# One chunk instead of eight for the merge of nodes that cross tile ends

### What does this kernel compute?

```python
kj = k[src] + e
alpha = jnp.einsum('ehc,ehc->eh', q[dst], kj) / jnp.sqrt(jnp.float32(C))
amax = jax.ops.segment_max(alpha, dst, num_segments=n)
ea = jnp.exp(alpha - amax[dst])
denom = jax.ops.segment_sum(ea, dst, num_segments=n)
alpha = ea / (denom[dst] + 1e-16)
msg = (v[src] + e) * alpha[:, :, None]
out = jax.ops.segment_sum(msg, dst, num_segments=n)
```

### What was edited?

A partition now holds RUN = 7 neighbouring tiles, so that all 832 last rows are in one chunk on 119 partitions. Within a partition, maxima are spread by two scans over (head, tile) and the rows are added along the tiles of a node by six chained multiply-adds. Over partitions, the keys and maxima of each partition's first and last tile are transposed, two scans over 256 end entries spread the maxima, and one product with a mask (same key, earlier partition) gives the sum that comes in from earlier partitions, added to the tiles of the first tile's node. The names of the next two tiles' first edges come as two small inputs in the needed layout. Nothing is gathered from extra_d. Only the last crossing of each node is scattered, in seven scatters, one for each tile position; the other rows have an index out of bounds. The engines' programs, cut:

```diff
+RUN = -(-TILES // P)
...
-    MR = 104
-    MC = TILES // MR
...
+    FULL, REST = TILES // RUN, TILES % RUN
+    row = carve(RUN, ROW)
...
         @block.sync
...
+            eng.wait_ge(zeroed, 1)
+            last_rows = part_d.rearrange("(t e) w -> t e w", e=P)[:, P - 1, :]
+            eng.dma_start(row[0:FULL], last_rows[0:FULL * RUN].rearrange("(p c) w -> p c w", c=RUN)).then_inc(rows_in, 16)
+            eng.dma_start(row[FULL:FULL + 1, 0:REST],
+                          last_rows[FULL * RUN:TILES].rearrange("(p c) w -> p c w", c=REST)).then_inc(rows_in, 16)
+            eng.dma_start(nxt.bitcast(I32), nexts[0]).then_inc(rows_in, 16)
+            eng.dma_start(nxt2.bitcast(I32), nexts[1]).then_inc(rows_in, 16)
...
         @block.gpsimd
...
-                eng.indirect_dma_start(ext[0:MR], None, extra_d, bass.IndirectOffsetOnAxis(
-                    from_i[0:MR].bitcast(I32), 0), bounds_check=NP - 1, oob_is_err=False).then_inc(ext_in, 16)
+            eng.memset(row.rearrange("p c w -> p (c w)"), 0.0).then_inc(zeroed, 1)
...
+            for c in range(RUN):
                 hold(eng, res_ready, c + 1, passed)
...
+                eng.indirect_dma_start(extra_d, bass.IndirectOffsetOnAxis(to_i[:, c:c + 1].bitcast(I32), 0),
+                                       row[:, c], None, bounds_check=NP - 1, oob_is_err=False).then_inc(res_out, 16)
+            eng.wait_ge(res_out, 16 * RUN)
...
         @block.tensor
...
+            hold(eng, summed, 1, passed)
+            eng.matmul(Sum[:, 0:MSG], carry_of, row[:, RUN - 1, 0:MSG], start=True, stop=True).then_inc(carried, 1)
...
         @block.vector
...
+            link(eng.tensor_tensor(linked[:, 1:], key[:, 1:], key[:, 0:RUN - 1], ALU.is_equal))
...
+            link(eng.tensor_tensor_scan(flat(left), keep[:, 0:H * RUN], flat(peaks), -BIG, ALU.add, ALU.max))
+            eng.tensor_tensor_scan(flat(top)[:, ::-1], keep[:, 1:][:, ::-1], flat(left)[:, ::-1], -BIG,
+                                   ALU.add, ALU.max).then_inc(ends_ready, 1)
...
+            link(eng.tensor_tensor_scan(ends_left[0:H], ends_keep[0:H, 0:2 * P], ends[0:H], -BIG, ALU.add, ALU.max))
+            eng.tensor_tensor_scan(ends_max[0:H, ::-1], ends_keep[0:H, 1:][:, ::-1], ends_left[0:H, ::-1], -BIG,
+                                   ALU.add, ALU.max).then_inc(full_ready, 1)
...
+            eng.tensor_tensor(gap, peaks, top, ALU.subtract).then_inc(gaps, 1)
+            eng.wait_ge(weights, 1)
...
+            eng.tensor_tensor(row[:, :, 0:D].rearrange("p c (h d) -> p c h d", h=H),
+                              row[:, :, 0:D].rearrange("p c (h d) -> p c h d", h=H),
+                              w.rearrange("p c (h o) -> p c h o", o=1).to_broadcast([P, RUN, H, C]), ALU.mult)
...
+            for c in range(1, RUN):
+                last = eng.scalar_tensor_tensor(row[:, c, 0:MSG], row[:, c - 1, 0:MSG], linked[:, c:c + 1],
+                                                row[:, c, 0:MSG], ALU.mult, ALU.add)
+                if c < RUN - 1:
+                    link(last)
+            last.then_inc(summed, 1)
...
+            eng.wait_ge(carried, 1)
...
+            for c in range(RUN):
+                eng.scalar_tensor_tensor(row[:, c, 0:MSG], Sum[:, 0:MSG], of_head[:, c:c + 1], row[:, c, 0:MSG],
+                                         ALU.mult, ALU.add).then_inc(res_ready, 1)
```

More of the change, by code:

```diff
@@ L39 @@
 ROW = MSG + H + 1
+RUN = -(-TILES // P)
+PEAK, NAME = slice(MSG, MSG + H), MSG + H
 HALVES = 2
@@ L104, in heads, with build @@
     return ap.rearrange("p (h c) -> p h c", h=H)
-def build(nc, x, dst, src_cols, dst_cols, prev_cols, edge_cols, L0_gnn_Wq, L0_gnn_bq, L0_gnn_Wk, L0_gnn_bk, L0_gnn_Wv, L0_gnn_bv,
+def build(nc, x, dst, src_cols, dst_cols, prev_cols, edge_cols, next_cols, next2_cols, L0_gnn_Wq, L0_gnn_bq, L0_gnn_Wk, L0_gnn_bk, L0_gnn_Wv, L0_gnn_bv,
           L0_gnn_We, L0_gnn_Ws, L0_gnn_bs, L0_mix_Wq, L0_mix_bq, L0_mix_Wk, L0_mix_bk, L0_mix_Wv, L0_mix_bv,
@@ L168, in build @@
                       kv_d, q_d, xn_d, xs_d, x1_d, part_d, slot_d)
-        stage(merge, ident, Carve(arena, ARENA), dst, part_d, extra_d)
+        stage(merge, ident, Carve(arena, ARENA), (next_cols, next2_cols), part_d, extra_d)
         stage(experts, ident, eps, node_f, last_i, Carve(arena, ARENA), part_d, extra_d, x1_d,
@@ L584, in edges_and_mix @@
     rank_f, first_f, name_f = tables
-    PEAK, NAME = slice(MSG, MSG + H), MSG + H
     E_ps, U, S, M = wide, psum[4:6], psum[6], psum[7]
@@ L1163, in _, with merge @@
             drive(eng, step)
-def merge(nc, sem, psum, ident, carve, dst, part_d, extra_d):
-    MR = 104
-    MC = TILES // MR
-    assert MR * MC == TILES
+def merge(nc, sem, psum, ident, carve, nexts, part_d, extra_d):
     FAR = 100000.0
[L1172 to L1179, removed]
-    passed = sem("mg_passed")
[L1182 to L1257, removed]
@@ new lines, in merge @@
+    FULL, REST = TILES // RUN, TILES % RUN
+    row = carve(RUN, ROW)
+    nxt, nxt2, own_i = carve(RUN), carve(RUN), carve(RUN)
+    own, over, goes_on, key, to_f, to_i = (carve(RUN) for _ in range(6))
+    linked, of_head, of_tail, no_head, no_tail = (carve(RUN) for _ in range(5))
+    peaks, left, top, gap, weight = (carve(H, RUN) for _ in range(5))
+    keep = carve(H * RUN + 1)
+    cand = carve(2, H, RUN)
+    before, carry_of = carve(P), carve(P)
+    ends, ends_max = carve(2 * P), carve(2 * P)
@@ new lines, in merge @@
+    ends_left, ends_keep = carve(2 * P), carve(2 * P + 1)
+    end_keys = carve(2 * P)
+    K, S, B, Sum = psum[0], psum[1], psum[2], psum[3]
+    passed = sem("mg_passed")
+    zeroed, made, rows_in, chain = sem("mg_zeroed"), sem("mg_made"), sem("mg_rows_in"), sem("mg_dve")
+    keys_made, keysT, ends_ready, endsT = sem("mg_keys"), sem("mg_keysT"), sem("mg_ends"), sem("mg_endsT")
+    full_ready, fullT, gaps, weights = sem("mg_full"), sem("mg_fullT"), sem("mg_gaps"), sem("mg_weights")
+    summed, carried, index_made, res_ready, res_out = (sem(n) for n in (
+        "mg_summed", "mg_carried", "mg_index", "mg_res", "mg_out"))
@@ L1259, in merge, with by_head, each_head @@
+    def by_head(ap):
+        return ap.rearrange("p c h -> p h c")
+    def each_head(ap):
+        return ap.rearrange("p (o c) -> p o c", o=1).to_broadcast([P, H, RUN])
     with nc.Block() as block:
@@ L1261, in _ @@
         def _(eng):
[L1262 to L1273, removed]
@@ L1275, in _ @@
-            drive(eng, chunk)
+            eng.wait_ge(zeroed, 1)
[4 more added lines that the diff above has]
+            eng.dma_start(nxt.bitcast(I32), nexts[0]).then_inc(rows_in, 16)
@@ L1277, in _ @@
+            eng.dma_start(nxt2.bitcast(I32), nexts[1]).then_inc(rows_in, 16)
         @block.gpsimd
         def _(eng):
-            for b in range(2):
-                eng.memset(prev_of[b].bitcast(I32), -1).then_inc(made, 1)
+            eng.memset(row.rearrange("p c w -> p (c w)"), 0.0).then_inc(zeroed, 1)
             eng.memset(keep, -BIG).then_inc(made, 1)
-            eng.iota(own1_i.bitcast(I32), pattern=[[0, 1]], base=1, channel_multiplier=1).then_inc(own_made, 1)
-            eng.wait_ge(own_made, 1)
@@ L1284, in _ @@
[L1284 to L1289, removed]
-                eng.indirect_dma_start(ext[0:MR], None, extra_d, bass.IndirectOffsetOnAxis(
-                    from_i[0:MR].bitcast(I32), 0), bounds_check=NP - 1, oob_is_err=False).then_inc(ext_in, 16)
+            eng.memset(ends_keep, -BIG).then_inc(made, 1)
@@ new lines, in _ @@
+            eng.memset(before, 1.0).then_inc(zeroed, 1)
+            eng.iota(own_i.bitcast(I32), pattern=[[1, RUN]], base=1, channel_multiplier=RUN).then_inc(zeroed, 1)
+            eng.wait_ge(zeroed, 3)
+            eng.tensor_copy(own, own_i.bitcast(I32)).then_inc(made, 1)
+            eng.affine_select(out=before, in_=before, compare_op=ALU.is_gt, fill=0.0, base=0, pattern=[[1, P]],
+                              channel_multiplier=-1).then_inc(made, 1)
+            hold(eng, index_made, 1, passed)
@@ L1299, in _ @@
+            eng.wait_ge(res_out, 16 * RUN)
         @block.tensor
         def _(eng):
[L1301 to L1308, removed]
-                hold(eng, scaled, 2 * c + 2, passed)
-                eng.matmul(Sum[0:MR, 0:MSG], same[0:MR], row[0:MR, 0:MSG], start=True, stop=True).then_inc(sum_ps, 1)
@@ L1312, in _ @@
-            drive(eng, chunk)
+            hold(eng, keys_made, 1, passed)
+            for n, c in enumerate((0, RUN - 1)):
+                mm = eng.transpose(K[:, n * P:(n + 1) * P], key[:, c:c + 1].to_broadcast([P, P]), ident[:])
+            mm.then_inc(keysT, 1)
+            hold(eng, ends_ready, 1, passed)
+            for n, c in enumerate((0, RUN - 1)):
+                mm = eng.transpose(S[0:H, n * P:(n + 1) * P], top[:, :, c], ident[:])
+            mm.then_inc(endsT, 1)
+            hold(eng, full_ready, 1, passed)
@@ L1314, in _ @@
+            for n in range(2):
+                mm = eng.transpose(B[:, n * H:(n + 1) * H],
```

(88 more changed lines are left out.)

### What did one profiled run look like?

How to read it: one execution, slowest core, us unless ns; L and a number is a source line. 1 busy time by engine, 2 the same in 40 slices (tenths; PEclk the granted TensorE clock), 3 DMA queues, 4 the chain that set the end, 5 groups by cost and what they waited for, 6 DMA issues and landing times. The chain is left out here.

```text
span 3444.3 us, 52301 instructions
## 1 busy us (share of the span) xinstructions
PE 2625.0 (76%) x12692; PEld 2044.7 (59%) x12693; DVE 2539.1 (74%) x5371; ACT 1281.1 (37%) x2908; POOL 2016.1 (59%) x2072
## 2 busy tenths in 40 slices
PE   6999588888888889888888888988610070399992
PEld 2444466677667677777677676776400060399991
DVE  5888588888888888888888888888735761244444
ACT  3555044444444444444444444444200120144440
POOL 1222677777777777777777777777514407433330
PEclk8999799999999999999999999999855555699996
DMA  7444789999988999998988999999714304322226
GB/s 197 134 135 135 245 268 280 289 279 282 285 273 273 278 276 285 285 286 275 282 272 272 280 288 282 277 285 282 211 42 131 107 0 174 119 71 70 71 72 235
DMA packets 391631, 738.91 MB, mean 215 GB/s; under 512 B 55215, under 2 KB 274011, under 8 KB 378156
## 3 DMA queue, kind: packets, MB, share of 16 engines
q1 hardware_dynamic: 249356, 352.63, 35.2%
q0 software_dynamic: 120928, 365.60, 32.2%
q10 hardware_dynamic: 21312, 20.29, 1.8%
HBM read 528.29 MB, written 211.02 MB: 215 GB/s over the span
## 5 line engine op out<-in xcount | busy, mean ns | idle before, releaser
L716 POOL DMA_INDIRECT arena<-q_d,arena x832 | 804.0, 966 | 253.4 <-issue 244.6
L714 POOL DMA_INDIRECT arena<-kv_d,arena x832 | 803.0, 965 | 254.6 <-issue 240.6
L793 PE MATMUL banks<-arena 128*128 128x256 f32 x3328 | 792.2, 390 | 48.5 <-DMA arena<-in_edge_cols 30.2
L793 PEld LDWEIGHTS banks<-arena 128*128 128x128 f32 x3328 | 648.9, 198 | 144.7 <-issue 23.6
L819 PE MATMUL banks<-arena 128*128 128x273 f32 x1664 | 516.9, 440 | 45.6 <-ACT arena L926 30.9
L926 ACT ACTIVATE arena<-banks 128x273 f32<-128x273 f32 x832 | 321.5, 398 | 264.7 <-PE banks L819 247.0
L819 PEld LDWEIGHTS banks<-arena 128*128 128x128 f32 x1664 | 301.2, 205 | 198.4 <-ACT arena L926 143.9
L1048 DVE TENSOR_TENSOR arena<-arena,banks 128x1024 f32<-128x1024 f32 x208 | 252.7, 1215 | 146.7 <-DMA arena<-q_d,arena 138.2
L1534 POOL DMA_INDIRECT y_d<-arena x105 | 127.8, 1217 | 279.1 <-DVE arena L1845 201.8
L349 PE MATMUL banks<-arena 128*128 128x512 f32 x588 | 267.5, 605 | 12.8 <-issue 5.8
L1050 DVE TENSOR_TENSOR banks<-arena,banks 128x1024 f32<-128x1024 f32 x208 | 255.5, 1228 | 7.2
(11 more groups left out here) (263 smaller groups left out, 4035.3 us busy)
## 6 DMA issues: line engine op xcount, KB each, us to landing
part_d<-arena SPq DMA_DIRECT2D x104, 1092.0 KB, 8.6
arena<-in_edge_cols SPq DMA_DIRECT2D x104, 1024.0 KB
slot_d<-arena SPq DMA_DIRECT2D x105, 136.0 KB
arena<-slot_d SPq DMA_DIRECT2D x105, 136.0 KB
arena<-kv_d,arena POOLq DMA_INDIRECT x832
arena<-q_d,arena POOLq DMA_INDIRECT x832
kv_d<-arena SPq DMA_DIRECT2D x49, 256.0 KB, 2.0
arena<-y_d SPq DMA_DIRECT2D x7, 1792.0 KB, 10.4
```

What stands on the lines that cost most here:

```text
L714: eng.indirect_dma_start(kv[b][:, t], None, kv_d, bass.IndirectOffsetOnAxis(src_c[b][:, t:t + 1].bitcast(I32), 0)).then_inc(done, 16)
L716: eng.indirect_dma_start(q[b][:, t], None, q_d, bass.IndirectOffsetOnAxis(dst_c[b][:, t:t + 1].bitcast(I32), 0)).then_inc(done, 16)
L793: mm = eng.matmul(E_ps[h][:, t * D:(t + 1) * D], ea[b][:, c, e:e + P], we[:, c], start=c == 0, stop=c == KD - 1)
```

### How fast was the old version?

| what | value |
|---|---|
| time, median of 3 runs | 3440.77 us (3437.43 to 3444.68) |
| the profiled execution's own time | 3446.13 us |
| its span | 3444.3 us |
| mean granted TensorE clock | 0.883 of full speed |
| PE, DVE, ACT, POOL busy | 76%, 74%, 37%, 59% of the span |

### What was predicted before the run?

Latency, not an engine, was taken to bound merge, the stage changed. Its terms (clearing, load, operations, scatters) summed to about 41 us against 95.7, so some 55 us go: 3385 us expected, between 3373 and 3397.

### Faster or slower?

The kernel now needs 1.5% less time.

The kernel now takes 3391.43 us, the median of 4 runs (3389.39 to 3394.01), against 3442.43 us (3437.43 to 3444.68) for the kernel before on the same chip (the three runs above and one more): a ratio of 0.9854, with a 95% interval of 0.9837 to 0.9871. That is 51 us less, of which the merge itself gives 43. The profiled execution took 3389.53 us, with a span of 3387.6 us.

What follows compares the result with a forecast made beforehand.

Steps and rivals of the forecast that it cites:

- the one chain: Merge: one round instead of eight and no gather from extra_d; about 41 us in all, against 95.7 us.
- The chain on VectorE: Merge's operations: small dependent operations about 7 us, product, adds, copies, scans and turns between engines; some 18 us.
- the scatters: End of merge: seven at 1.31 us each, not waiting for one another, the last needing 5.0 us; 13 us.
- The product over 1792 elements: In merge's VectorE operations: at most 7 x 0.42 us.
- Two terms of the 18 us: In merge's operations: 2.5 us for five copies and scans of 256 elements, about 3 us for turns to TensorE and ScalarE.
- Clearing the rows: Start of merge: 1911 elements a partition, between 2 and 3.6 us.
- The feared case: Merge's seven scatters each take a full round of 11 us, 77 us instead of 9; about 3454 us; slower: chance 0.01.
- The load: Merge's load: 3.7 us as for the first chunk, and 3.1 us more for 908 KB at 291 GB/s.
- That only merge would move: Behind merge's barrier nothing changes: the expert stage starts at the same half clock with the same loads; some 55 us go.
- the 41 forecast: Whole merge after the change: clearing, load, operations and scatters sum to about 41 us, against 95.7 us before.

### Why was the prediction right, and which of its steps were not?

The forecast was 3385 us with a range of 3373 to 3397; 3391.43 us was measured, 51 us less than the 3442.43 us before.

**The main cause of the gain is that the merge runs once instead of eight times, with no round through memory.** Merge fell from 95.7 to 53.1 us. The two parts were measured apart: with eight chunks but no gather of extra_d and no wait for the scatter before it, which leaves out the carry from chunk to chunk, merge took 65.1 us. So 31 of the 43 us are the round through memory (the gather, the scatter and the waits for both), and 12 are the chain of small operations done once (28 us) less what the new load lost (16 us). The prediction said that latency and not an engine sets this stage, and that the one chain has a single round in place of eight and no gather; that holds.

**The chain on VectorE and the scatters were priced rightly.** Some 18 us, and 1 us more until the first scatter, were forecast for the operations; 16.5 us were measured. The product over 1792 elements took 2.03 us, under its bound of 2.9. Two terms of the 18 us had no row behind them (2.5 us for copies and scans, 3 us for the turns to other engines), so what the 16.5 us bear out is their sum with the others. Clearing the rows took 1.7 us, a little under its bounds of 2 and 3.6. The scatters were to follow at 1.31 us without waiting for one another, with 13 us to the next stage; they followed at 1.30 us, with 11.8 us. The feared case, seven full rounds of 11 us, did not occur.

**The load was mis-sized by 16 us.** The sum took 6.8 us for it: the first chunk's 3.7 us, and 3.1 us more at 291 GB/s, the rate at which the next stage's loads move. It took 23.0 us at about 46 GB/s, the DMA engines busy for 0.14 of their time, some 2 of 16. The step that failed was to take the rate of other loads for one of 118 partitions. With the load cut into 112 and 6 partitions the wait was 7.4 us, merge 37.4 us and the kernel 3380.14 us (0.9804 of the kernel before), so the forecast's term was about right for a load over all engines (258 GB/s). With the three small loads issued first, the large one still took 22.5 us; the small load whose issue had lasted 15.65 us was issued in 0.80 us and had only stood behind it.

**That only merge would move was wrong too, the other way.** The prediction gave no term to the stages around merge. The stage of the edges ahead of it became about 10 us shorter between the two profiled executions: GpSimd's 1664 gathers set its length, and each took 960 ns on average where it had taken 966. It depends on the program's text and not on merge's work, which runs later: with one unused gather added to the one-chunk merge, while GpSimd waits there anyway, the gathers ahead took 963 ns on average, and the kernel 3400.25 us, against 3393.35 us with 16 semaphore increments added in that place. The increments alone did not set it (a median gather of 953 ns as without them), and neither did the two new inputs declared in the kernel before (3445.68 against 3447.95 us). What makes a gather's time change stays open. The number of scatters and gathers in the program and their order were not tried one by one.

The two errors, merge 12 us longer than the 41 forecast and some 8 us gained elsewhere (51 less 43, by the medians), partly cancelled. Without the second the time would have been about 3399 us, just above the range, so that the forecast's range held is in part luck.

### What carries over to other kernels?

When a small stage between two barriers is a chain of chunks that hand a value on through memory, count its rounds: doing the work once, with more of it per partition, is worth the rounds and the repeated small operations together. When a load gets a new shape, read the rate of that shape and not of the neighbour's: a load of 118 partitions kept about 2 of 16 DMA engines busy here, and cutting it into 112, a multiple of 16, and 6 gave back 16 us. When an instruction repeated thousands of times sets a stage's length, look at its mean before and after any change, however far away, before giving the whole difference to the change.

### What did the runs show of the hardware that was not expected?

A load of 118 partitions of 7 rows each moved 44 to 47 GB/s at a DMA share of 0.13 to 0.14; one of 112 partitions, with one of 6 behind it, moved 258 GB/s with all engines busy. A load of one partition issued behind the slow one held the issuing queue for 15.65 us; issued ahead of it, 0.80 us.

The same gather of 128 rows on GpSimd took at least 949 ns in the kernels with the one-chunk merge, 952 ns in that kernel with one more gather and in the one with eight chunks and no gather in merge, and 956 ns in the kernel before and in that with the inputs alone. Over 1664 gathers such a step of 3 to 4 ns is 5 to 7 us.
